# Attention and expert feed-forward: order of tanh, second norm, group weights and start-up loads changed

### What is the reference?

```python
x = x + attention(layernorm(x), ctx, ctx) @ Wc.T + bc     # 16 heads of 16, 4 key groups
n = layernorm(x)
p, e = top_k(softmax(n @ gate_weight.T), 8)               # 32 experts
w = sum of p / p.sum() over the merge group of each e     # 8 groups
for each of the 8 groups: gate, up = split(n @ gate_up[dominant[g]].T)
                          y_g = (silu(gate) * up) @ down[dominant[g]].T
out = x + sum over g of w[:, g] * y_g
```

### What does the change do?

In the steady step, ScalarE does the first tanh of the up projection ahead of the two exponentials. VectorE forms the second norm (`xn2`) right after the statistics of the first norm, the first norm and the expert selection (`sel`) ahead of `prob_rec`, `inner_lo` and `ON`, and the group weights ahead of `OT_lo`. At the start, the ScalarE queue fetches two pairs of `x` and the small weights, the SyncE queue begins with the expert numbers and fetches each expert's weights as soon as its number is read. The first 11 weight units all go in step 0, through three banks (U0, U1, PV), the other 6 in step 1. The group masks move from VectorE to GpSimd.

```diff
+        NGU = 3 + PIECES * KC
+        PREP_BANKS = [U[0], U[1], PV]
-        PREP = [[range(0), range(0), range(0, 2)]]
-        for i in range(1, 3):
-            a = 8 * i - 6
-            PREP.append([range(a, a + 3), range(a + 3, a + 6), range(a + 6, a + 8)])
+        PREP = [[range(0), range(0, 3), range(3, NGU)],
+                [range(NGU, NGU + 2), range(NGU + 2, NGU + 4), range(NGU + 4, NU)]]
...
-            load(X, x_rows, 0, EARLY, x_early)
+            sp.dma_start(DOM[:, :], dominant.rearrange("(a g) -> a g", a=1)).then_inc(dom_in, 16)
             load(CTX, ctx_rows, 0, EARLY, ctx_early)
-            sp.dma_start(DOM[:, :], dominant.rearrange("(a g) -> a g", a=1)).then_inc(dom_in, 16)
...
+            load(X, x_rows, 2, EARLY, x_early)
             sp.wait_ge(dom_in, 16)
-            experts = [sp.value_load(DOM[0:1, g:g + 1], min_val=0, max_val=E - 1) for g in range(G)]
+            experts = []
             for g in range(G):
+                experts.append(sp.value_load(DOM[0:1, g:g + 1], min_val=0, max_val=E - 1))
                 sp.dma_start(GU_raw[:, g, :, :], gate_up[bass.ds(experts[g], 1), :, :]
...
@@ values, on TensorE
                     pe.wait_ge(v_in, 64 * p + 64)
+                    if first(p, 0):
+                        pe.wait_ge(prep_lo, NGU)
...
@@ start of the scalar engine
+            act.dma_start(X[:, 0:2, :], x_rows[:, 0:2, :]).then_inc(x_first, 16)
+            for c in range(KC):
+                for h2 in range(2):
+                    act.dma_start(WC_raw[:, c, h2, :, :], wc[c * P:(c + 1) * P, :]
...
+            act.dma_start(GW_raw[:, :], gate_w).then_inc(router_in, 16)
             act.dma_start(BC[:, :], bc.rearrange("(a d) -> a d", a=1).to_broadcast([P, D])).then_inc(bias_in, 16)
...
@@ step of the scalar engine
+                if u is not None:
+                    tanh(u, 0)
                 if s is not None:
                     exps(s, 0)
-                if u is not None:
-                    tanh(u, 0)
...
+                if ln is not None:
+                    xs_part_hi(ln)
                 if v is not None:
                     act.wait_ge(on_ready, v + 1)
...
-                if ln is not None:
-                    xs_part_hi(ln)
@@ step of the vector engine
+                if m is not None:
+                    dve.wait_ge(rs2_ready, m + 1)
+                    dve.tensor_scalar(xn2[:, :], pair(X, m), ...).then_inc(xn2_ready, 1)
                 if u is not None:
                     dve.wait_ge(top_ready, u + 1)
...
                     gated(u, 1)
-                prob_rec(s, 0), inner_lo(d, 1), ON of v
+                norm1(ln)
                 sel of u
-                norm1(ln)
-                xn2 of m
-                OT_lo of v
+                prob_rec(s, 0), inner_lo(d, 1), ON of v
                 wsum of u, prob_sum(s, 1), rden of u, prob_rec(s, 1), WG of u
+                OT_lo of v
                 gated(u, 2)
```

More of the change, by code:

```diff
@@ L138, in xattn_moe_kernel @@
         PV = bank("PV")
+        x_first = sem("x_first")
         x_early = sem("x_early")
@@ L244, in xattn_moe_kernel @@
         NU = len(units)
+        NGU = 3 + PIECES * KC
+        PREP_BANKS = [U[0], U[1], PV]
         def unit_bank(n):
-            cols = U[n % 2][:, 0:units[n][4]]
+            cols = (PREP_BANKS[n % 3] if n < NGU else U[(n - NGU) % 2])[:, 0:units[n][4]]
             return cols.rearrange("p (k e) -> p k e", k=KC) if units[n][0] == "router" else cols
@@ L262, in xattn_moe_kernel @@
         LAST = PAIRS + 4
-        PREP = [[range(0), range(0), range(0, 2)]]
-        for i in range(1, 3):
-            a = 8 * i - 6
-            PREP.append([range(a, a + 3), range(a + 3, a + 6), range(a + 6, a + 8)])
         NONE = [range(0)] * 3
-        PREP = [[[n for n in place if n < NU] for place in places] for places in PREP]
+        PREP = [[range(0), range(0, 3), range(3, NGU)],
+                [range(NGU, NGU + 2), range(NGU + 2, NGU + 4), range(NGU + 4, NU)]]
+        assert NGU % 3 == 2 and FC == 6
         def schedule(eng, step):
@@ L429, in prepare @@
                     kind, which = units[n][:2]
-                    if n >= 2:
-                        pe.wait_ge(prep_lo, n - 1)
-                    tb = U[n % 2]
+                    if n >= 3:
+                        pe.wait_ge(prep_lo, n - 2 if n < NGU else n - 1)
+                    tb = PREP_BANKS[n % 3] if n < NGU else U[(n - NGU) % 2]
                     if kind == "wc":
@@ L533, in _ @@
         def _(act):
+            act.dma_start(X[:, 0:2, :], x_rows[:, 0:2, :]).then_inc(x_first, 16)
+            for c in range(KC):
+                for h2 in range(2):
+                    act.dma_start(WC_raw[:, c, h2, :, :], wc[c * P:(c + 1) * P, :]
+                                  .rearrange("o (g a d) -> o g a d", g=NG, a=2)[:, :, h2, :]).then_inc(wc_in, 16)
+            act.dma_start(GW_raw[:, :], gate_w).then_inc(router_in, 16)
             act.dma_start(BC[:, :], bc.rearrange("(a d) -> a d", a=1).to_broadcast([P, D])).then_inc(bias_in, 16)
+            act.dma_start(MGI[:, :], merge_groups.rearrange("(a e) -> a e", a=1).to_broadcast([P, E])).then_inc(router_in, 16)
             def xs_part_hi(p):
@@ L697, in inner_lo @@
                                   ALU.subtract).then_inc(a_lo, 1)
[L699 to L705, removed]
             def prepare(place):
@@ L741, in step @@
                     dve.wait_ge(x_in, 16 * (ln - EARLY + 1))
+                if first(ln, 2):
+                    dve.wait_ge(x_early, 16)
                 if ln is not None:
@@ L745, in step @@
                     dve.wait_ge(st1_ready, ln + 1)
+                if m is not None:
+                    dve.wait_ge(rs2_ready, m + 1)
+                    dve.tensor_scalar(xn2[:, :], pair(X, m), ag2[:, 0:1], rs2[:, 0:1], ALU.subtract, ALU.mult).then_inc(xn2_ready, 1)
                 if u is not None:
@@ L758, in step @@
                     gated(u, 1)
+                if ln is not None:
+                    norm1(ln)
+                if u is not None:
+                    dve.wait_ge(rest_ready, u + 1)
+                    dve.wait_ge(ex_ready, u + 1)
+                    dve.scalar_tensor_tensor(out=sel[:, :], in0=rest[:, :], scalar=TAKEN, in1=EX[:, :],
+                                             op0=ALU.is_equal, op1=ALU.mult).then_inc(sel_ready, 1)
                 if s is not None:
@@ L795, in step @@
                     dve.tensor_scalar(WG[:, :], wsum[:, 0:G], rden[:, 0:1], 0.5, ALU.mult, ALU.mult).then_inc(wg_ready, 1)
+                if v is not None:
+                    dve.wait_ge(ot_hi, v + 1)
+                    dve.tensor_tensor(OT_lo[:, :, :, :].rearrange("p a b t -> p b a t"),
+                                      ON[:, :].rearrange("p (b a t) -> p b a t", b=2, a=2),
+                                      OT_hi[:, :, :, :].rearrange("p a b t -> p b a t").bitcast(F32), ALU.subtract).then_inc(ot_lo, 1)
                 if u is not None:
@@ L814, in _ @@
             dve.tensor_copy(ident_r[:, :], ident[:, :]).then_inc(identr_ready, 1)
-            dve.wait_ge(x_early, 16)
+            dve.wait_ge(x_first, 16)
             for p in range(2):
@@ L821, in _ @@
                 norm1(p)
-                if p == 1:
-                    group_masks()
                 xs_part_lo(p)
@@ L888, in xs_part_lo, with group_masks @@
                                    ALU.subtract).then_inc(xs_lo, 1)
+            def group_masks():
+                pool.wait_ge(router_in, 32)
+                pool.tensor_copy(MGF[:, :], MGI[:, :]).then_inc(mgf_ready, 1)
+                pool.wait_ge(mgf_ready, 1)
+                for g in range(G):
+                    mk = pool.tensor_scalar(MASK[:, g, :], MGF[:, :], float(g), None, ALU.is_equal)
+                mk.then_inc(masks_ready, 1)
             def step(ld, ln, nxt, s, v, m, u, d, prep):
@@ L902, in step @@
                     k_lo(nxt)
+                    if first(nxt, 2):
+                        group_masks()
                     add_bias(nxt)
```

### What did one profiled run look like?

One profiled execution on the slowest core, in us unless ns is written; L12 is line 12 of the kernel. 1 busy time (PEld: TensorE's weight loads), 2 busy tenths in 40 slices (PEclk: granted clock), 3 DMA queues, 4 the chain that ended last, 5 costly groups with the idle time before them and its releaser, 6 DMA issues.

```text
span 428.5 us, 11639 instructions
## 1 busy us (share of the span) xinstructions
PE 391.3 (91%) x3122; PEld 366.6 (86%) x3122; DVE 369.6 (86%) x1181; ACT 284.1 (66%) x818; POOL 270.1 (63%) x393
## 2 busy tenths in 40 slices
PE   0478789999999999999999999999999999998995
PEld 0467679999999999999999999999999999998984
DVE  3867789999999999999999999999999999987752
ACT  1645577767777677777677766677776777765531
POOL 3403266677777766666777777666667677755453
PEclk9856699999999999999999999999999999999998
DMA  4840110111111111111111111111111100111000
GB/s 103 191 87 4 21 24 18 24 34 34 31 32 32 34 34 34 18 22 33 34 33 31 31 34 34 34 31 21 21 34 34 32 17 20 18 20 18 15 14 24
DMA packets 54851, 14.56 MB, mean 34 GB/s; under 512 B 44946, under 2 KB 54834, under 8 KB 54834
## 3 DMA queue, kind: packets, MB, share of 16 engines
q1 hardware_dynamic: 54690, 14.22, 15.3%
q10 hardware_dynamic: 144, 0.13, 0.1%
HBM read 10.14 MB, written 4.19 MB: 33 GB/s over the span
## 4 chain that ended last, share of the span: by engine, by line
PE 39%; DVE 30%; issue 13%; POOL 8%; ACT 6%; DVEq 2%; DMA 1%; POOLq 1%; ACTq 0%
PE U L402 5%; PE U L404 5%; PE U L403 5%; POOL AW L873 4%; DVE pden L675 3%; PE T L413 3%; POOL GW L869 3%; DVE st L635 3%; DVE SM L670 3%; DVE xn L777 3%; PE SB L420 3%; PE SB L421 3%; PE SB L422 3%; PE T L378 2%; PE PV L388 2%
## 5 line engine op out<-in xcount | busy, mean ns | idle before, releaser
L402 PE MATMUL U<-WU_hi,X_hi 128*128 128x384 f32 (+1 forms) x256 | 92.1, 360 | 0.0
L404 PE MATMUL U<-WU_hi,X_lo 128*128 128x384 f32 (+1 forms) x256 | 87.4, 341 | 0.0
L403 PE MATMUL U<-WU_lo,X_hi 128*128 128x384 f32 (+1 forms) x256 | 87.1, 340 | 0.0
L869 POOL TENSOR_TENSOR GW<-GT,WG 128x384 f32<-128x384 f32 x64 | 53.1, 829 | 29.6 <-DVE WG L795 29.4
L873 POOL TENSOR_TENSOR AW<-AU,GW 128x384 f32<-128x384 f32 x64 | 64.9, 1014 | 6.5 <-DVE AU L689 0.5
L832 POOL TENSOR_TENSOR rs<-ag,half 128x1 f32<-128x1 f32 x64 | 35.2, 550 | 52.3 <-DVE ag L642 52.3
L880 POOL TENSOR_TENSOR selg<-MASK,sel 128x288 f32<-128x288 f32 x32 | 29.0, 907 | 46.8 <-DVE sel L771 46.8
L420 PE MATMUL SB<-DN_hi,AT_hi 128*128 128x256 f32 x192 | 57.5, 299 | 0.0
L558 ACT ACTIVATE PR<-SM 128x512 f32<-128x512 f32 x64 | 40.2, 631 | 25.8 <-DVE SM L670 25.8
L572 ACT ACTIVATE AT_hi<-T 128x384 fp32r<-128x384 f32 x64 | 32.0, 501 | 36.7 <-PE T L413 36.7
L421 PE MATMUL SB<-DN_lo,AT_hi 128*128 128x256 f32 x192 | 54.6, 284 | 0.0
(11 more groups left out here) (88 smaller groups left out, 1059.1 us busy)
## 6 DMA issues: line engine op xcount, KB each, us to landing
out<-X SPq DMA_DIRECT2D x32, 128.0 KB, 1.7
X<-in_x SPq DMA_DIRECT2D x28, 128.0 KB, 2.0
VB<-in_ctx SPq DMA_DIRECT2D x128, 16.0 KB, 2.1
GU_raw<-in_L_ffn_gate_up_proj SPq DMA_DIRECT2D x8, 192.0 KB, 3.9
CTX<-in_ctx SPq DMA_DIRECT2D x28, 32.0 KB, 1.7
DN_raw<-in_L_ffn_down_proj SPq DMA_DIRECT2D x8, 96.0 KB, 4.0
X<-in_x SPq DMA_DIRECT2D x1, 512.0 KB, 5.7
WC_raw<-in_L_xattn_Wc SPq DMA_DIRECT2D x4, 64.0 KB, 4.2
```

What stands on the lines that cost most here:

```text
L402: pe.matmul(o, X2_hi[:, k, :], WU_hi[:, k, cols], start=(k == 0), stop=False)
L403: pe.matmul(o, X2_hi[:, k, :], WU_lo[:, k, cols], start=False, stop=False)
L404: m = pe.matmul(o, X2_lo[:, k, :], WU_hi[:, k, cols], start=False, stop=(k == KC - 1))
L869: pool.tensor_tensor(GW[:, cols].rearrange("p (g i) -> p g i", i=I), GT[:, cols].rearrange("p (g i) -> p g i", i=I), WG[:, n * h:(n + 1) * ...
```

### How fast was the old version?

| | before |
|---|---|
| median of 3 runs | 428.35 us (428.12 to 430.03) |
| the profiled execution: its own time, span | 430.31 us, 428.5 us |
| TensorE matmul busy | 391.3 us (91%) |
| VectorE busy | 369.6 us (86%) |
| ScalarE, GpSimd busy | 284.1 us (66%), 270.1 us (63%) |

### What happened to the run time?

About level: a run takes 0.4% less time than it did.

| | before | after |
|---|---|---|
| median of 20 runs each | 429.45 us | 427.78 us (426.10 to 428.15) |
| ratio to before | | 0.996, 95% interval 0.9949 to 0.9971 |
| span of the profiled execution | 428.5 us | 425.7 us |
| VectorE busy | 369.6 us | 355.2 us |
| one step in the loop, from scores to scores (mean of steps 5 to 27) | 11.83 us | 12.05 us |

The kernel became 0.4% faster. Both waits that the change aimed at are gone, and yet a step of the loop takes 0.2 us longer. These are the slices of the page after.

The account below looks back on a forecast made before the run. VectorE and TensorE pace the loop together, and TensorE's own work becomes the floor. From 428.35 us, 10 us in the loop and 9 us at the start come off: 409.4, so 410 us, range 401 to 420.

Parts of the forecast that it names:

- 10 us gained in the loop: Loop: 0.35 us per step, counted instead of VectorE's 0.54 us wait, in the 28 steps that carry all stages, 10 us.
- 9 us at the start: Start: with three banks and one run, 11 weight units end at about 20 us; steps 1 to 3 take 31, not 40.
- the two waits would go: Loop: VectorE's 0.54 us per step for the first tanh mostly goes, and TensorE's 0.24 us for the weighted activations goes.
- TensorE's own work would then be the floor: Loop: no arithmetic is taken away, so TensorE's own work bounds the step; 0.35 us per step gained, not 0.54.
- The way to slower that was named: Loop: low attention output behind group weights; TensorE waits about 0.5 us in 28 steps, 14 us; some 433 us; slower 0.05.

### Why was the prediction wrong?

The prediction was 410 us (401 to 420), from 10 us gained in the loop and 9 us at the start. Measured were 427.78 us, 1.7 us below before. The main cause is in the loop: the new order of VectorE lengthened the circuit that sets the step, from VectorE's sum with the output projection over the low part of the activations' second half to TensorE's next projection and back. From the scores of step 5 to those of step 27, 22 steps, it took 265.1 us after and 260.3 us before. Two runs show it. With the first norm alone moved behind the low part of the activations, the kernel after fell from 427.78 to 420.5 us; with two steps to a pass of the loop, and no change of order, it fell to 422.74 us.

- **That the two waits would go: right.** VectorE's 0.54 us for the first tanh and TensorE's 0.24 us for the weighted activations are gone from the waits after. With ScalarE's order put back, the first returns (12.4 us in 23 steps) and the kernel takes 444.9 us, so ScalarE's new order is worth some 17 us within the new order of VectorE.
- **That TensorE's own work would then be the floor, 0.35 us a step: wrong.** This is the step that failed. The sum took each engine's waits one by one and did not follow what the two moved norms delay. On VectorE they now stand, with the expert selection, ahead of the low part of the activations: together 0.75 us more, and the turn of the loop 0.27 us more, against 0.63 us that the gone wait for the tanh gives back. TensorE waits 0.4 us a step for that part, with its second down half, last up piece and output projection behind it, and VectorE's next step begins only with the projection. The step became 12.05 us instead of 11.83 us. Moving one norm of 0.32 us back out of the circuit shortened the step by 0.30 us.
- **A cost that the prediction did not have: the turn of the loop.** From the last gated product of a step to the first score maximum of the next, VectorE took 0.87 us on average in the loop before (0.82 to 0.93) and 1.14 us after; in the written-out steps of both it is 0.71 to 0.73 us. After the change VectorE has been idle for 0.86 us shortly ahead of the turn; with ScalarE's order put back it was idle there for 0.3 us, and the turn took 1.14 us as well. With two steps to a pass, 12 turns fewer, the kernel after gained 5.0 us by the medians (3.8 us by the profiled spans) and the kernel before nothing (ratio 1.0016). The Trainium skill says in "Advanced Engine Details and Errata", section "Sequencer and Instruction Queues", that a sequencer pushes engine instructions into a queue, eight deep on VectorE, where they wait for their semaphores, and that others can be read and queued while a control instruction executes. By that, a turn should cost little while the queue is full and show once a wait has drained it; the trace agrees, with 0.1 to 0.2 us over the written-out steps before and 0.4 us after. That the queue is what hides it was not tested by itself.
- **That the start gives 9 us: too much.** The first eleven units of weights were to end at about 20 us and ended at 25.5 us; step 1 began at 24.93 us instead of 20.43 us, since ScalarE took out the expert units only from 19.66 us on. Steps 1 to 3 then took 33.3 us, where 31 were forecast and 40.1 stood before. The start by itself, with the old order of the steps, is worth 5.1 us (424.42 against 429.5 us), 5.6 us at the scores of step 4; 3.3 us of these go to the new step orders before step 4.
- **The way to slower that was named, the late low part of the attention output: not it in the loop.** TensorE has no wait for it there, and with it put back ahead of the group weights the step stays at 12.05 us and the time at 428.76 us. At the start TensorE does wait for it, 1.6 us in step 3, but when it is put ahead, 0.21 us of that wait stay and 0.75 us for the weighted activations come right behind.
- **Left out of the sum: the end.** From the scores of the last step to the end it took 47.5 us before and 44.4 us after, 3.1 us less in the two profiled executions and more than the whole gain. Some 2 us of it go with the new order: with the new start and the old order the end took 46.4 us. Among the written-out steps, TensorE waited 1.14 and 0.98 us for the weighted activations before, and 0.72 us once after. The other 1.1 us go with TensorE's clock in the profiled execution of the kernel before: after TensorE had waited 1.10 and 1.38 us for the last weighted activations, the granted clock was 0.50 from 422 to 425 us, the lower of its two levels (1.2 GHz). With the new start and the old order TensorE waited the same 1.10 and 1.38 us there, and the clock stayed at 1.00 through its last matmuls, as it did in the kernel after.

What remains open is how far the loop could fall with the second norm out of the circuit as well; that was not tried. With the first norm moved, a step took 11.75 us, and its chain already ran over ScalarE's copies. In the written-out steps near the end of the kernel after, TensorE does a step with the same matmuls as in the loop, and without a wait, in 11.4 us (scores at 369.89 and 381.26 us). So the floor that the prediction used is real, but the loop did not come to it.

### What carries over to other kernels?

When engines wait for each other in a ring, do not price a move by the idle time beside it: follow the ring from one step into the next, and add what now stands ahead of the result that another engine needs. An instruction that does not feed that result should stay behind it, even if its own inputs are ready. And look at where a loop turns: here, on an engine that waited shortly ahead of the turn, the turn was part of the step.

### What did the runs show of the hardware?

The second norm on VectorE, the same 128 x 256 instruction, took 0.88 us on average in the loop before, where it began while GpSimd multiplied the masks, and 0.41 us after, where GpSimd was idle; that is where most of VectorE's 14 us less of busy time come from. Two rows of before:

```profile
200.34 0.92 POOL L880 TENSOR_TENSOR selg<-MASK,sel 128x288 f32<-128x288 f32 x1 [1.27 <-DVE sel L771]
...
200.50 0.91 DVE L777 TENSOR_SCALAR xn<-X,ag,rs 128x256 f32 x1
```

In the run with the first norm moved behind the low part, that norm began under the same GpSimd work and grew from 0.41 to 0.57 us. The Trainium skill says in "SBUF — State Buffer", section "Who interferes with whom", that VectorE and GpSimd share a port pair which an instruction of this kind (`tensor_scalar`) can use, and that whichever engine comes first holds it for a whole instruction while the other is blocked. These rows agree: in both runs the norm ended 0.15 us after GpSimd's instruction. The shorter norm did not make the step shorter: it grew from 11.83 to 12.05 us with the new order.

Issuing eight transfers from ScalarE's queue kept that engine busy from 0.74 to 5.5 us, and its table load of 1.28 us began only then: the first pair of `x` was ready for statistics 2.8 us sooner (3.65 against 6.46 us), the first scores only 1.65 us sooner (10.89 against 12.54 us).
